# VectorE's expert chunks as max(h, -b), with their bias sent once through the second weights

## The chip, the cores and the metric

The kernel runs on the 8 cores of one Trainium2 chip, one sequence of the batch on each core, with no exchange between cores. The metric is the device time in microseconds of the slowest core; lower is better.

## The reference

One transformer block on `x` of shape (8, 512, 128), in float32: attention (16 heads of 8, causal) over a twice normalised input, then a layer of 8 experts with a top-2 gate.

```python
x = x + attn(layernorm(x), ...)          # attn adds its own input too
u = layernorm(x)
gate = u @ W_gate                        # 8 experts
mask = softmax(where(gate >= second_largest(gate), gate, -inf))
h = relu(einsum('bsd,edh->bseh', u, W1) + b1)     # hidden width 512
y = einsum('bseh,ehd->bsed', h, W2) + b2
x = x + (y * mask[..., None]).mean(axis=-2)
```

All experts are computed for all tokens, and the mask weighs them. A matmul of full float32 accuracy is made of three in the one-pass format fp32r: each operand is split into a rounded high part and the low part that is left, and low x high, high x low and high x high are summed in PSUM.

## The kernel before, in words

Everything of a sequence stays on its core. The order of work of each engine is a list written ahead (`tensor_plan`, `scalar_plan`, `vector_plan`, `pool_plan`); tables such as `TENSOR_AT`, `SCALAR_AT` and `VECTOR_AT` place single steps behind a head (t, h) of the attention, and `TENSOR_BY`, `VECTOR_BY` ahead of a chunk n of the experts. Each engine runs its list strictly in order, and semaphores join them.

**Attention** has 8 stages t (two halves of 256 tokens times four groups of four heads), four heads h each. For each head TensorE makes scores twice: once for the row maxima (`MX`, L1032, read by VectorE at L844), once transposed (`ST`, L1057, read by ScalarE's Exp at L719); then it multiplies with the values (`PV`, L1074). Between them lie small steps that use two or three "work" banks of PSUM in turn (`WORK_STEPS`): among them `B1T` at (4, 0), the transpose of b1 and b2 (L986, copied to `b_t` by ScalarE at L671), the transposes `NT` and `AT` (L971), and the output projection `WO` at (6, 0) (L1091). A step may take a work bank once the step that had it last is read (`bank_free`). Meanwhile the weights arrive in `w_raw` in eight pieces, ScalarE or VectorE makes `w_hi` (L731, L852), and GpSimd `w_lo` (L644).

**Experts.** `SUMS` lists 14 sums (expert, tokens), for experts 0 to 4 once per half, for 5 and 6 over all 512 tokens, for 7 once per half. Each has C = 4 chunks of 128 hidden units, so NCH = 56 chunks n. TensorE computes `L1(n)` (L1125 to L1127, three matmuls) ten chunks ahead of `L2(n)` (L1143, L1144, L1146, which add into one of two sum banks). Between the two, the hidden values are made twice from PSUM: `HID` writes the rounded `h_hi` (ScalarE L757, VectorE L932) and the full `hr` (ScalarE L761, VectorE L936), each as relu(h + b). `HL` (`hidden_lo`, L537) then subtracts them to `h_lo`, from SBUF to SBUF, on GpSimd or VectorE. Which engine does what:

```python
LO_ON = ["vector" if n % 4 == 1 else "gpsimd" for n in range(NCH)]
HID_ON = ["vector" if n < FILL or n % 4 == 3 else "scalar" for n in range(NCH)]   # FILL = 6
```

That is 19 chunks of `HID` on VectorE and 37 on ScalarE; 14 of `HL` on VectorE and 42 on GpSimd. A PSUM bank of `L1` is free again when both parts of `HID` are made.

**Sum and mask.** `CB(n)` on VectorE adds b2 to a finished sum, multiplies with the mask row of its expert (L951) and adds up (L955); L2 of sum n + 2 waits for it. The masks of a half of the tokens come by this chain: the norm of the attention's result (`WO`, `X1` L871 to L882, GpSimd L648, `XN2` L888), its transpose `X2T` (L971, ScalarE L739, L740), the gate `GT` (L1102, L901 to L908), `GE` (L745, L916 to L922), the transpose `MKT` (L1108, copied by ScalarE at L749), then SyncE stores them (L575) and loads them back broadcast to all partitions (L583: 256 KB for experts 0 and 1 into `junk`, 768 KB for the rest). For the first half this happens during the end of attention, for the second half during the experts. `OT` (L971, L959) transposes and adds the residual at the end.

Of the kernel before, what the change touches and what calls it, by code (L numbers as in the profile page):

```python
# [19 lines left out]
P = 128  # L20
# [12 lines left out]
HALF = S // 2  # L33
# [30 lines left out]

LO_ON = ["vector" if n % 4 == 1 else "gpsimd" for n in range(NCH)]
HID_ON = ["vector" if n < FILL or n % 4 == 3 else "scalar" for n in range(NCH)]


# [30 lines left out]
def slots():  # L99

    at, m = [], HG + LEAD
    for n, heads in enumerate(MX_HEADS):
# [14 lines left out]
             ("B1T",): (4, 0), ("QS", 7): (4, 1), ("AT", 0): (5, 3), ("X2T", 0): (6, 3), ("GE", 0): (7, 0)}  # L117
VECTOR_AT = {("KP", 1): (0, 2), ("VP", 0): (0, 3), ("QP", 1): (0, 3), ("VP", 1): (1, 2), ("X1", 0, 0): (6, 0),
             ("X1", 0, 1): (6, 0), ("X1", 0, 2): (6, 0), ("X1", 0, 3): (6, 0), ("XN2", 0): (6, 3), ("X2L", 0): (6, 3),
# [14 lines left out]

TENSOR_BY = {("NT", 7): 0, ("AT", 1): 2, ("WO", 1): 3, ("X2T", 1): 8, ("GT", 1): 10, ("MKT", 1): 15}
SCALAR_BY = {("AT", 1): 11, ("X2T", 1): 17, ("GE", 1): 22, ("MKT", 1): 27}
VECTOR_BY = {("NT", 7): 7, ("X1", 1, 0): 12, ("X1", 1, 1): 12, ("X1", 1, 2): 13, ("X1", 1, 3): 13, ("XN2", 1): 14,
             ("X2L", 1): 17, ("GT", 1): 19, ("GE", 1): 20}
POOL_BY = {("X1", 1): 8}
# [126 lines left out]

WORK_STEPS = ("B1T", "YT", "KP", "QP", "VP", "KS", "QS", "NMT", "NT", "AT", "WO", "X2T", "GT", "MKT", "OT")
WORK_AT = {s: n for n, s in enumerate(s for s in PE_PLAN if s[0] in WORK_STEPS)}
# [26 lines left out]
def moe_block_kernel(nc, x, ln_w, ln_b, wqkv, wo, w_gate, w1, b1, w2, b2, out):  # L295
# [7 lines left out]
    with ExitStack() as ctx:  # L303
# [147 lines left out]
        l1_filled = sem("l1_filled")  # L451
        h_lo_ready = {engine: sem(f"h_lo_ready_{engine}") for engine in ("gpsimd", "vector")}
        hidden_ready = {engine: sem(f"hidden_ready_{engine}") for engine in ("scalar", "vector")}
# [65 lines left out]
        def lo_done(n):  # L519

            return h_lo_ready[LO_ON[n]], LO_ON[:n + 1].count(LO_ON[n])

# [8 lines left out]
        def hidden_lo(eng, engine, n):  # L531
# [125 lines left out]
        def _(act):  # L657
# [3 lines left out]
            def one(step):  # L661
# [106 lines left out]
        def _(dve):  # L768
            v = nc.vector

            def one(step):
# [153 lines left out]
                elif k == "HID":  # L925
# [40 lines left out]
        def _(pe):  # L966
# [7 lines left out]
            def one(step):  # L974
# [212 lines left out]
```

## Time and profile before

| what | us |
|---|---|
| median of the three runs | 126.93 |
| the three runs | 126.19, 126.93, 129.76 |
| the profiled execution: its time | 125.36 |
| the profiled execution: span of its slowest core (core 4) | 123.6 |
| spans of the eight cores | 120.2 to 123.6 |

The span runs from the first to the last instruction of a core; the execution's own time is 1.8 us more. All times in rows are microseconds from the span's start. Attention fills roughly the first 60 us, the first six chunks overlap its last stage, and the experts last from there to about 119 us.

### The profile page before, as it was taken

To read this page: it belongs to the slowest core of one execution; us is meant where nothing else is said; L and a number is where in the kernel's file an instruction comes from. 1 tells how busy PE (TensorE), PEld (TensorE's weight loads), DVE (VectorE), ACT (ScalarE), POOL (GpSimd) and SP (SyncE) were. 2 spreads that over 40 slices of the span, in tenths; PEclk is the share of its full clock that TensorE was granted. 3 is DMA by queue.
4 is the path that set the end of the run, shared out by engine and by line. 5 is a ranking of instruction groups with operands and counts; after the bars stand their busy time and mean duration, and the time that the engine had idled before them with its cause. 6 is when DMAs were issued, how large, how long until landed. Compare 5 with 4: busy or idle time off the path is not lost.

```text
span 123.6 us, 2762 instructions; the slowest of 8 cores (120.2 to 123.6 us)
## 1 busy us (share of the span) xinstructions
PE 110.0 (89%) x847; PEld 91.7 (74%) x847; DVE 99.4 (80%) x299; ACT 79.0 (64%) x186; POOL 89.8 (73%) x115
## 2 busy tenths in 40 slices
PE   4879989999999699999799999889798499999971
PEld 4767779886877457756667889689797488988860
DVE  5596979777999487796887768999991699899981
ACT  2215658866967877687575577795799368976200
POOL 7399939788878566648426825979999599999800
PEclk9999999999999999999999999999999999999998
DMA  2530010134643516150150257000019900000002
GB/s 85 134 129 0 11 35 11 48 102 131 200 123 100 156 38 152 27 166 0 23 152 3 34 104 185 22 0 3 11 33 63 229 14 0 0 5 0 0 0 85
DMA packets 10429, 8.07 MB, mean 65 GB/s; under 512 B 1144, under 2 KB 9392, under 8 KB 10416
## 3 DMA queue, kind: packets, MB, share of 16 engines
q1 hardware_dynamic: 9984, 7.71, 25.3%
q10 hardware_dynamic: 432, 0.20, 0.6%
q8 instruction: 7, 0.11, 0.4%
q14 instruction: 6, 0.05, 0.2%
HBM read 6.84 MB, written 0.28 MB: 58 GB/s over the span
## 4 chain that ended last, share of the span: by engine, by line
PE 65%; DVE 10%; DMA 8%; issue 7%; ACT 6%; SPq 2%; POOL 1%; ACTq 0%
PE pv_ps L1074 8%; PE shared L1032 7%; PE st_ps L1057 6%; PE shared L1125 5%; DMA w_raw<-in_w_dram 5%; PE shared L1127 4%; PE shared L1126 4%; PE pv_ps L1143 3%; PE pv_ps L1146 3%; DMA early<-in_x_dram 3%; PE pv_ps L1144 3%; PE st_ps L1146 2%; PE st_ps L1144 2%; PE st_ps L1143 2%; PE shared L971 2%
## 5 line engine op out<-in xcount | busy, mean ns | idle before, releaser
L844 DVE CUSTOM_DVE_ANT_0 junk<-shared,mask 128x128 f32<-128x128 f32 (+1 forms) x64 | 28.8, 488 | 6.9 <-PE shared L1032 5.1
L719 ACT ACTIVATE p<-st_ps 128x384 f32<-128x384 f32 (+1 forms) x48 | 24.4, 528 | 6.7 <-PE st_ps L1057 6.4
L638 POOL TENSOR_SCALAR_AFFINE_SELECT p<-p 128x256 f32<-128x256 f32 x32 | 13.4, 428 | 12.7 <-ACT p L719 12.6
L644 POOL TENSOR_TENSOR w_lo<-w_raw,w_hi 128x512 fp32r<-128x512 f32 x16 | 20.7, 1295 | 1.8 <-ACT w_hi L731 1.4
L1032 PE MATMUL shared<-kz,q 128*128 128x128 f32 (+1 forms) x64 | 20.4, 369 | 0.7 <-DVE qn L844 0.5
L1057 PE MATMUL st_ps<-q,kz 128*128 128x256 f32 x96 | 19.1, 281 | 0.0
L1057 PEld LDWEIGHTS st_ps<-q,kz 128*128 128x128 f32 x96 | 15.7, 189 | 3.2 <-ACT p L719 1.2
L537 POOL TENSOR_TENSOR kz<-p,kz 128x256 fp32r<-128x256 f32 (+1 forms) x15 | 14.7, 995 | 2.8 <-DVE p L936 2.8
L1125 PE MATMUL shared<-x,w_lo 128*128 128x256 f32 (+1 forms) x44 | 14.0, 318 | 2.1 <-DVE p L936 1.5
L1032 PEld LDWEIGHTS shared<-kz,q 128*128 128x128 f32 x64 | 10.6, 189 | 5.2 <-issue 3.9
L757 ACT ACTIVATE kz<-shared,b_t 128x256 fp32r<-128x256 f32 (+1 forms) x17 | 8.6, 503 | 8.8 <-PE shared L1127 8.8
L1074 PE MATMUL pv_ps<-p,v_op 128*32 128x256 f32 (+1 forms) x192 | 13.0, 354 | 0.4 <-ACT o_sb L726 0.4
L1127 PE MATMUL shared<-x,w_hi 128*128 128x256 f32 (+1 forms) x44 | 13.0, 295 | 0.0
L1126 PE MATMUL shared<-x,w_hi 128*128 128x256 f32 (+1 forms) x44 | 13.0, 294 | 0.0
L537 POOL TENSOR_TENSOR kq<-p,q 128x256 fp32r<-128x256 f32 (+1 forms) x12 | 11.2, 954 | 1.7 <-DVE p L936 1.7
L537 POOL TENSOR_TENSOR kz<-early,kz 128x256 fp32r<-128x256 f32 x15 | 12.3, 841 | 0.0
L1125 PEld LDWEIGHTS shared<-x,w_lo 128*128 128x128 f32 x44 | 8.3, 188 | 3.6 <-DVE p L936 2.3
L955 DVE TENSOR_TENSOR attn<-attn,o_sb 128x256 f32<-128x256 f32 (+1 forms) x12 | 8.7, 727 | 0.4
L761 ACT ACTIVATE p<-shared,b_t 128x256 f32<-128x256 f32 (+1 forms) x17 | 9.0, 531 | 0.0
L1126 PEld LDWEIGHTS shared<-x,w_hi 128*128 128x128 f32 x44 | 8.3, 189 | 0.2
L982 PE MATMUL st_ps<-ident 128*128 128x128 f32 x34 | 7.0, 377 | 1.6 <-POOL ident L598 1.6
L1127 PEld LDWEIGHTS shared<-x,w_hi 128*128 128x128 f32 x44 | 8.3, 188 | 0.2
(143 smaller groups left out, 303.3 us busy)
## 6 DMA issues: line engine op xcount, KB each, us to landing
w_raw<-in_w_dram SPq DMA_DIRECT2D x8, 512.0 KB, 4.5
p<-masks SPq DMA_DIRECT2D x2, 768.0 KB, 9.1
kz<-x SPq DMA_DIRECT2D x24, 32.0 KB, 1.9
junk<-masks SPq DMA_DIRECT2D x2, 256.0 KB, 6.5
early<-in_x_dram SPq DMA_DIRECT2D x2, 128.0 KB, 3.2
out_dram<-xr SPq DMA_DIRECT2D x2, 128.0 KB, 1.9
wqkv_s<-in_wqkv_dram ACTq DMA_DIRECT2D x1, 192.0 KB, 3.1
wo_s<-in_wo_dram SPq DMA_DIRECT2D x1, 64.0 KB, 3.4
```

The source lines that it names most:

```text
L537: engine.tensor_tensor(h_lo[n % RING][:, 0:tokens], hr[n % RING][:, 0:tokens], h_hi[n % RING][:, 0:tokens].bitcast(F32), ALU.subtract).the ...
L638: g.affine_select(out=v, in_=v, compare_op=ALU.is_ge, fill=0.0, base=0, pattern=[[0, 2], [1, P]], channel_multiplier=-1).then_inc(p_masked, 1)
L644: g.tensor_tensor(w_lo[:, n, part], w_raw[:, at % WRAW, part], w_hi[:, n, part].bitcast(F32), ALU.subtract).then_inc(w_lo_ready, 1)
L719: a.activation(p[:, s % 2, h, 4 * u:4 * u + w // P, :].rearrange("p b q -> p (b q)"), st_ps[:, n % 2, 0:w], ACT.Exp, scale=scale).then_inc ...
L761: a.activation(hr[n % RING][:, 0:tokens], l1_banks[L1_BANK[n]][:, 0:tokens], ACT.Relu, bias=b_t[:, e * C + c:e * C + c + 1]).then_inc(hidd ...
L844: last = v.tensor_tensor_reduce(out=junk[:, n % 2, at:at + w], in0=bank_of(step)[:, at:at + w], in1=mask[:, S - w:S], op0=ALU.add, op1=ALU ...
L1032: last = t.matmul(bank_of(step)[:, at:at + w], q1[:, g, i * P:(i + 1) * P], kz[:, g, h, 0:w], start=True, stop=True)
L1057: last = t.matmul(st_ps[:, n % 2, at:at + tiles * P], kz[:, g, h, j * P:(j + 1) * P], q2[:, s % 2, first:first + tiles * P], start=True, s ...
L1074: last = t.matmul(pv_ps[R * h:R * h + R, s % 2, first:first + tiles * P], v_op[:, j, HG * g + h, :], p[:, s % 2, h, 4 * u + at // P:4 * u ...
L1125: t.matmul(bank, w1_of(w_lo, e, c), x2_hi[:, cols], start=True, stop=False)
L1126: t.matmul(bank, w1_of(w_hi, e, c), x2_lo[:, cols], start=False, stop=False)
L1127: t.matmul(bank, w1_of(w_hi, e, c), x2_hi[:, cols], start=False, stop=True).then_inc(l1_filled, 1)
```

## The change

VectorE no longer forms relu(h + b) for its 19 chunks. It uses relu(h + b) = max(h, -b) + b. The rounded part is max(h, -b) from PSUM; the low part is made by one instruction that reads PSUM again and subtracts the rounded part, so that neither `hr` nor `HL` is needed for these chunks. What is missing is W2 times b over these chunks, a column that is the same for all tokens of a half. TensorE computes it in four steps `BC` (two experts each): per chunk and half two matmuls with the 128x128 blocks w_lo and w_hi against b_t split in high and low (2 columns). They count 18, 8, 8 and 8 matmuls, 42 in all. VectorE adds the two columns and b2 to `b_sum`, which `CB` uses in place of b2. `BC` 0 stands behind head (5, 0), `BC` 1 behind (6, 0) ahead of `AT`/`WO`, `BC` 2 ahead of L2(0) behind `NT` 7, `BC` 3 ahead of L2(36). GpSimd now makes `HL` of all 37 chunks of ScalarE. `BC` takes its turn in the work banks, which shifts the turns of the later steps.

```diff
-LO_ON = ["vector" if n % 4 == 1 else "gpsimd" for n in range(NCH)]
+def shifted(e, half):
+    return [c for n, other, c, first, tokens in CHUNKS if HID_ON[C * n + c] == "vector" and other == e and first <= half * HALF < first + tokens]
...
 # TENSOR_AT:  + ("BC", 0): (5, 0), ("BC", 1): (6, 0)
 # VECTOR_AT:  + ("B1T",): (4, 1), ("BC", 0): (5, 0), ("BC", 1): (6, 0)      (ahead of X1)
 # TENSOR_BY:  + ("BC", 2): 0 (behind NT 7), ("BC", 3): 36
 # VECTOR_BY:  + ("BC", 2): 8, ("BC", 3): 47
...
-    plan += [("HL", n) for n in range(FILL - 1) if LO_ON[n] == "vector"] + [("NT", LAST - 1)]
+    plan += [("NT", LAST - 1)]
...
-        if 0 <= n - 1 < NCH and LO_ON[n - 1] == "vector":
-            plan.append(("HL", n - 1))
...
-        if LO_ON[n] == "gpsimd":
+        if HID_ON[n] == "scalar":
             plan.append(("HL", n))
...
@@ scalar, B1T
                     a.activation(b_t[:, :], bank_of(step)[:, 0:E * C + E], copy).then_inc(b_t_ready, 1)
+                    act.wait_ge(b_t_ready, 1)
+                    a.activation(b_parts[:, :, 0], b_t[:, 0:E * C], copy).then_inc(b_hi_ready, 1)
@@ vector
-                    v.tensor_scalar(h_hi..., l1_banks..., b_t[...], 0.0, ALU.add, ALU.max).then_inc(hidden_ready["vector"], 1)
-                    if n >= RING:
-                        dve.wait_ge(*lo_done(n - RING))
-                    v.tensor_scalar(hr..., l1_banks..., b_t[...], 0.0, ALU.add, ALU.max).then_inc(hidden_ready["vector"], 1)
-                elif k == "HL":
-                    hidden_lo(dve, v, step[1])
+                    v.tensor_scalar(h_hi..., l1_banks..., b_neg[...], None, ALU.max).then_inc(hidden_ready["vector"], 1)
+                    dve.wait_ge(*hi_done(n))
+                    v.scalar_tensor_tensor(out=h_lo..., in0=l1_banks..., scalar=b_neg[...], in1=h_hi...,
+                                           op0=ALU.max, op1=ALU.subtract).then_inc(hidden_ready["vector"], 1)
+                elif k == "B1T":
+                    dve.wait_ge(b_t_ready, 1)
+                    v.tensor_scalar(b_neg[:, :], b_t[:, 0:E * C], -1.0, None, ALU.mult).then_inc(b_neg_ready, 1)
+                    dve.wait_ge(b_hi_ready, 1)
+                    v.tensor_tensor(b_parts[:, :, 1], b_t[:, 0:E * C], b_parts[:, :, 0]..., ALU.subtract).then_inc(b_parts_ready, 1)
+                elif k == "BC":
+                    n = step[1]
+                    work_full(dve, step)
+                    v.tensor_reduce(b_sum[:, 2 * n:2 * n + 2, :], bank_of(step)[:, 0:8]..., X, ALU.add).then_inc(b_sum_read, 1)
+                    dve.wait_ge(b_sum_read, n + 1)
+                    v.tensor_tensor(b_sum[...], b_sum[...], b_t[:, E * C + 2 * n:...]..., ALU.add).then_inc(b_sum_ready, 1)
@@ CB
+                    dve.wait_ge(b_sum_ready, e // 2 + 1)
-                    v.scalar_tensor_tensor(..., scalar=b_t[:, E * C + e:E * C + e + 1], in1=mb[e][:, cols], ...)
+                    v.scalar_tensor_tensor(..., scalar=b_sum[:, e, first // HALF:first // HALF + 1], in1=mb[e][:, cols], ...)
@@ tensor
+                elif k == "BC":
+                    n = step[1]
+                    pe.wait_ge(b_parts_ready, 1)
+                    pe.wait_ge(w_lo_ready, split_of(E // 2 + n))
+                    for e in range(2 * n, 2 * n + 2):
+                        for half in range(2):
+                            at = 4 * (e % 2) + 2 * half
+                            for c in shifted(e, half):
+                                first, final = c == shifted(e, half)[0], c == shifted(e, half)[-1]
+                                t.matmul(bank[:, at:at + 2], w2_of(w_lo, e, c), b_parts[:, e * C + c, :], start=first, stop=False)
+                                last = t.matmul(bank[:, at:at + 2], w2_of(w_hi, e, c), b_parts[:, e * C + c, :], start=False, stop=final)
+                    last.then_inc(work_filled, 1)
```

## Rows read from the trace of the kernel before

**Rows 1.** The page: span, busy shares, and the chain that ended last by engine.

```profile
span 123.6 us, 2762 instructions; the slowest of 8 cores (120.2 to 123.6 us)
PE 110.0 (89%) x847; PEld 91.7 (74%) x847; DVE 99.4 (80%) x299; ACT 79.0 (64%) x186; POOL 89.8 (73%) x115
...
PE 65%; DVE 10%; DMA 8%; issue 7%; ACT 6%; SPq 2%; POOL 1%; ACTq 0%
```

**Rows 2.** Stretches, core 4: length, busy PE, PEld, DVE, ACT, POOL, clock, DMA.

```profile
45.64:51.85 6.21, 6.21 (x58) 4.30 (x59) 4.46 (x17) 4.11 (x9) 4.70 (x7) 1.00 0.35 87
70.40:87.80 17.40, 15.37 (x124) 14.35 (x123) 15.39 (x40) 13.50 (x37) 11.86 (x16) 1.00 0.25 56
97.40:119.40 22.00, 22.00 (x139) 19.83 (x140) 20.85 (x33) 12.92 (x26) 18.52 (x17) 1.00 0.07 21
```

**Rows 3.** The chain from the mask copy to L2(28), timeline of core 4.

```profile
87.80 0.36 ACT L749 ACTIVATE m_t<-shared 8x256 f32<-8x256 f32 x1
...
89.49 0.36 SPq L583 DMA_DIRECT2D junk<-masks  x1
...
96.84 0.48 DVE L951 SCALAR_TENSOR_TENSOR attn<-pv_ps,b_t,junk 128x256 f32<-128x256 f32 x1 [3.54 <-issue]
...
97.38 0.38 PE L1143 MATMUL pv_ps<-kz,w_lo 128*128 128x256 f32 x1 [1.99 <-DVE attn L951]
```

**Rows 4.** Core 2: its span, its mask load and its CB 5.

```profile
core 2: 120.2 us, clock 0.986
...
88.64 0.36 SPq L583 DMA_DIRECT2D junk<-masks  x1
...
92.36 0.47 DVE L951 SCALAR_TENSOR_TENSOR attn<-pv_ps,b_t,junk 128x256 f32<-128x256 f32 x1
```

**Rows 5.** VectorE's subtractions of `HL` by tile, from 66 us: busy us, mean ns.

```profile
L537 DVE TENSOR_TENSOR kz<-early,kz 128x256 fp32r<-128x256 f32 x5 | 5.7, 1140 | 0.0
L537 DVE TENSOR_TENSOR kz<-p,kz 128x256 fp32r<-128x256 f32 (+1 forms) x5 | 4.6, 912 | 0.0
L537 DVE TENSOR_TENSOR kq<-p,q 128x256 fp32r<-128x256 f32 (+1 forms) x4 | 3.1, 776 | 0.4 <-ACT p L761 0.4
```

**Rows 6.** VectorE from PSUM: a second part of `HID`, and L951.

```profile
L936 DVE TENSOR_SCALAR p<-shared,b_t 128x256 f32<-128x256 f32 x9 | 4.3, 473 | 0.0
...
L951 DVE SCALAR_TENSOR_TENSOR o_sb<-st_ps,b_t,p 128x256 f32<-128x256 f32 x4 | 1.9, 474 | 0.1
```

**Rows 7.** Matmuls with few columns: timeline; one weight load, from the page.

```profile
79.85 0.53 PEld L1102 LDWEIGHTS shared<-wg_s,x_t 128*128 128x128 f32 x4
79.97 0.51 PE L1102 MATMUL shared<-wg_s,x_t 128*128 128x8 f32 x4
80.33 0.36 PE L1143 MATMUL st_ps<-q,w_lo 128*128 128x256 f32 x1
...
L1125 PEld LDWEIGHTS shared<-x,w_lo 128*128 128x128 f32 x44 | 8.3, 188 | 3.6 <-DVE p L936 2.3
```

**Rows 8.** TensorE around the places of `BC` 0 and `BC` 1.

```profile
44.53 0.39 PE L1032 MATMUL shared<-kz,q 128*128 128x384 f32 x1
...
45.64 0.64 PE L1074 MATMUL pv_ps<-p,v_op 128*32 128x256 f32 x8 [0.26 <-ACT o_sb L726]
...
52.06 0.66 PE L1091 MATMUL shared<-wo_s,a_t 128*128 128x128 f32 x4
...
53.31 0.64 PE L1074 MATMUL pv_ps<-p,v_op 128*32 128x256 f32 x8 [0.18 <-ACT o_sb L726]
53.88 0.50 PE L1032 MATMUL shared<-kz,q 128*128 128x512 f32 x1
```

**Rows 9.** TensorE's stalls between NT 7 and the masks.

```profile
72.01 0.39 PE L1125 MATMUL shared<-x,w_lo 128*128 128x256 f32 x1 [0.28 <-DVE p L936]
...
77.93 0.41 PE L971 MATMUL shared<-ident,xr 128*128 128x128 f32 x2 [0.44 <-DVE xr L888]
...
83.55 0.38 PE L1125 MATMUL shared<-x,w_lo 128*128 128x256 f32 x1 [0.50 <-DVE p L936]
```

More of the change, by code:

```diff
@@ L117 @@
              ("B1T",): (4, 0), ("QS", 7): (4, 1), ("AT", 0): (5, 3), ("X2T", 0): (6, 3), ("GE", 0): (7, 0)}
-VECTOR_AT = {("KP", 1): (0, 2), ("VP", 0): (0, 3), ("QP", 1): (0, 3), ("VP", 1): (1, 2), ("X1", 0, 0): (6, 0),
+VECTOR_AT = {("B1T",): (4, 1), ("BC", 0): (5, 0), ("BC", 1): (6, 0), ("KP", 1): (0, 2), ("VP", 0): (0, 3), ("QP", 1): (0, 3), ("VP", 1): (1, 2), ("X1", 0, 0): (6, 0),
              ("X1", 0, 1): (6, 0), ("X1", 0, 2): (6, 0), ("X1", 0, 3): (6, 0), ("XN2", 0): (6, 3), ("X2L", 0): (6, 3),
@@ L133 @@
 MX_HEADS = [1, 1, 1, 1, 1, 1, 0, 2, 1, 1, 1, 1, 1, 1, 1, 1, 1, 1, 1, 1, 1, 1, 1, 1, 1, 1, 0, 0, 0, 0, 0, 0]
-TENSOR_BY = {("NT", 7): 0, ("AT", 1): 2, ("WO", 1): 3, ("X2T", 1): 8, ("GT", 1): 10, ("MKT", 1): 15}
+TENSOR_BY = {("NT", 7): 0, ("BC", 2): 0, ("AT", 1): 2, ("WO", 1): 3, ("X2T", 1): 8, ("GT", 1): 10, ("MKT", 1): 15, ("BC", 3): 36}
 SCALAR_BY = {("AT", 1): 11, ("X2T", 1): 17, ("GE", 1): 22, ("MKT", 1): 27}
-VECTOR_BY = {("NT", 7): 7, ("X1", 1, 0): 12, ("X1", 1, 1): 12, ("X1", 1, 2): 13, ("X1", 1, 3): 13, ("XN2", 1): 14,
-             ("X2L", 1): 17, ("GT", 1): 19, ("GE", 1): 20}
+VECTOR_BY = {("NT", 7): 7, ("BC", 2): 8, ("X1", 1, 0): 12, ("X1", 1, 1): 12, ("X1", 1, 2): 13, ("X1", 1, 3): 13, ("XN2", 1): 14,
+             ("X2L", 1): 17, ("GT", 1): 19, ("GE", 1): 20, ("BC", 3): 47}
 POOL_BY = {("X1", 1): 8}
@@ L265 @@
 PE_PLAN = tensor_plan()
-WORK_STEPS = ("B1T", "YT", "KP", "QP", "VP", "KS", "QS", "NMT", "NT", "AT", "WO", "X2T", "GT", "MKT", "OT")
+WORK_STEPS = ("B1T", "BC", "YT", "KP", "QP", "VP", "KS", "QS", "NMT", "NT", "AT", "WO", "X2T", "GT", "MKT", "OT")
 WORK_AT = {s: n for n, s in enumerate(s for s in PE_PLAN if s[0] in WORK_STEPS)}
@@ L331, in moe_block_kernel @@
         b_t = sb("b_t", [P, E * C + E])
+        b_neg = sb("b_neg", [P, E * C])
+        b_parts = sb("b_parts", [P, E * C, 2], F32R)
+        b_sum = sb("b_sum", [P, E, 2])
         w_raw = sb("w_raw", [P, WRAW, 2 * H])
@@ L407, in moe_block_kernel @@
         b_t_ready = sem("b_t_ready")
+        b_neg_ready = sem("b_neg_ready")
+        b_hi_ready = sem("b_hi_ready")
+        b_parts_ready = sem("b_parts_ready")
+        b_sum_read = sem("b_sum_read")
+        b_sum_ready = sem("b_sum_ready")
         work_filled = sem("work_filled")
@@ L451, in moe_block_kernel @@
         l1_filled = sem("l1_filled")
-        h_lo_ready = {engine: sem(f"h_lo_ready_{engine}") for engine in ("gpsimd", "vector")}
+        h_lo_ready = sem("h_lo_ready")
         hidden_ready = {engine: sem(f"hidden_ready_{engine}") for engine in ("scalar", "vector")}
@@ L485, in work_read @@
                 "B1T": (b_t_ready, 1),
+                "BC": (b_sum_read, n + 1),
                 "YT": (y_t_ready, n + 1),
@@ L519, in lo_done @@
         def lo_done(n):
-            return h_lo_ready[LO_ON[n]], LO_ON[:n + 1].count(LO_ON[n])
+            return (h_lo_ready, HID_ON[:n + 1].count("scalar")) if HID_ON[n] == "scalar" else hidden_done(n)
         def hi_done(n):
@@ L537, in hidden_lo @@
             engine.tensor_tensor(h_lo[n % RING][:, 0:tokens], hr[n % RING][:, 0:tokens], h_hi[n % RING][:, 0:tokens].bitcast(F32),
-                                 ALU.subtract).then_inc(h_lo_ready[LO_ON[n]], 1)
+                                 ALU.subtract).then_inc(h_lo_ready, 1)
         block = ctx.enter_context(nc.Block())
@@ L931, in one @@
                         dve.wait_ge(l2_done, n - RING + 1)
-                    v.tensor_scalar(h_hi[n % RING][:, 0:tokens], l1_banks[L1_BANK[n]][:, 0:tokens], b_t[:, e * C + c:e * C + c + 1], 0.0,
-                                    ALU.add, ALU.max).then_inc(hidden_ready["vector"], 1)
-                    if n >= RING:
-                        dve.wait_ge(*lo_done(n - RING))
-                    v.tensor_scalar(hr[n % RING][:, 0:tokens], l1_banks[L1_BANK[n]][:, 0:tokens], b_t[:, e * C + c:e * C + c + 1], 0.0,
-                                    ALU.add, ALU.max).then_inc(hidden_ready["vector"], 1)
-                elif k == "HL":
-                    hidden_lo(dve, v, step[1])
+                    v.tensor_scalar(h_hi[n % RING][:, 0:tokens], l1_banks[L1_BANK[n]][:, 0:tokens], b_neg[:, e * C + c:e * C + c + 1], None,
+                                    ALU.max).then_inc(hidden_ready["vector"], 1)
@@ new lines, in one @@
+                    dve.wait_ge(*hi_done(n))
+                    v.scalar_tensor_tensor(out=h_lo[n % RING][:, 0:tokens], in0=l1_banks[L1_BANK[n]][:, 0:tokens],
+                                           scalar=b_neg[:, e * C + c:e * C + c + 1], in1=h_hi[n % RING][:, 0:tokens].bitcast(F32),
+                                           op0=ALU.max, op1=ALU.subtract).then_inc(hidden_ready["vector"], 1)
[3 more added lines that the diff above has]
+                    dve.wait_ge(b_hi_ready, 1)
+                    v.tensor_tensor(b_parts[:, :, 1], b_t[:, 0:E * C], b_parts[:, :, 0].bitcast(F32), ALU.subtract).then_inc(b_parts_ready, 1)
+                elif k == "BC":
+                    n = step[1]
+                    work_full(dve, step)
+                    v.tensor_reduce(b_sum[:, 2 * n:2 * n + 2, :], bank_of(step)[:, 0:8].rearrange("p (e a b) -> p e a b", e=2, a=2),
+                                    X, ALU.add).then_inc(b_sum_read, 1)
+                    dve.wait_ge(b_sum_read, n + 1)
+                    v.tensor_tensor(b_sum[:, 2 * n:2 * n + 2, :], b_sum[:, 2 * n:2 * n + 2, :],
+                                    b_t[:, E * C + 2 * n:E * C + 2 * n + 2].rearrange("p (e a) -> p e a", a=1).broadcast_to([P, 2, 2]),
+                                    ALU.add).then_inc(b_sum_ready, 1)
@@ L950, in one @@
                         dve.wait_ge(y_ready, n)
-                    v.scalar_tensor_tensor(out=whole[:, cols], in0=sum_banks[n % 2][:, 0:tokens], scalar=b_t[:, E * C + e:E * C + e + 1],
+                    dve.wait_ge(b_sum_ready, e // 2 + 1)
+                    v.scalar_tensor_tensor(out=whole[:, cols], in0=sum_banks[n % 2][:, 0:tokens], scalar=b_sum[:, e, first // HALF:first // HALF + 1],
                                            in1=mb[e][:, cols], op0=ALU.add, op1=ALU.mult).then_inc(y_ready if e == 0 else masked_ready, 1)
```

2 rows, old and new, of the table TENSOR_AT are left out of this document.

## The prediction

> **What bounds the kernel now.** I read the page first. TensorE is busy for 89% of the span and holds 65% of the chain that ended last; VectorE is second with 80% busy and 10% of the chain [rows 1]. A share over the whole span can't tell what 13 us less on VectorE are worth, so I cut the span into stretches [rows 2]. In the attention from 45.64 to 51.85 TensorE is busy for all of the 6.21 us. From NT 7 (70.4) to ScalarE's copy of the second half's masks (87.8) it is busy for 15.37 of 17.40 us: it has stalls. In the tail from 97.4 to 119.4 it is busy for 22.00 of 22.00 us; VectorE's 20.85 us there lie beside it.
>
> Between the last two lies the one long stall. The timeline shows how it comes about [rows 3]: ScalarE copies the mask at 87.80, the broadcast load is issued at 89.49, VectorE's CB 5 starts at 96.84 after 3.54 us of idle time that no engine ended (so the load did, 7.35 us after its issue), and L2(28), which needs the sum bank that CB 5 reads, starts at 97.38 after 1.99 us of idle TensorE. From there 22 us of dense matmuls lead to the end. So the end of core 4 is: the time of the mask copy, plus a load of fixed length, plus the dense tail. Core 2 shows the counterpart: its load is issued at 88.64, its CB 5 starts at 92.36 without idle time, and its span is 120.2 us, 3.4 less [rows 4]. The slowest core sets the time, so the chain by way of the load counts.
>
> This gives three places where the change can act: TensorE's attention up to NT 7, the chain from NT 7 to the mask copy, and the tail. Between the mask copy and L2(28) nothing is gained but a longer wait.
>
> **What the change takes off VectorE.** 14 subtractions of `HL` go: 5.7 + 4.6 + 3.1 = 13.4 us of busy time [rows 5]. The second instruction of a chunk stays one from PSUM: the old form takes 473 ns; a scalar_tensor_tensor of PSUM and SBUF over the same 128x256 takes 474 ns (L951) [rows 6], so the 19 chunks cost the same. The new one waits for its predecessor's result; I estimate 0.1 us for that wait, 1.9 us in all. Bounds: 0 and 0.3 us each. About 11 us net are saved, beside TensorE; they count only where TensorE waits for VectorE. The `CB` gains a wait for `b_sum`, which is ready two chunks or more earlier by the plans: nothing. GpSimd has 37 instead of 42 subtractions, and no row shows TensorE waiting for it: nothing, at most its faster release. `B1T`'s three small instructions on ScalarE and VectorE fall at about 39 us, ahead of a wait of both for a weight load: nothing, and 0.4 us if that cover were gone.
>
> **What one matmul of `BC` costs.** The trace has no 128x128 weights in fp32r against 2 columns. The nearest is the gate: four matmuls with 8 columns start at 79.97 and the next one at 80.33, so 0.09 us each; their four weight loads take 0.53 us with 0.188 us for one alone, so (0.53 - 0.188)/3 = 0.114 us apart [rows 7]. The load sets the pace, not the columns. The lower bound is 0.07 us, from eight matmuls with 32-column weights (53.31 to 53.88) [rows 8]; the upper one 0.188 us, a load that nothing hides [rows 7]. I take 0.10, between the gate's two readings: 1.8, 0.8, 0.8 and 0.8 us for `BC` 0 to 3.
>
> The Trainium skill, TensorE: Matmul & The Clock Gate, section LDWEIGHTS (loading the stationary operand), gives a weight load the columns divided by 1.2 in ns, whatever the rows: 107 ns here, and 42 of them are an estimated 4.5 us. The gate's loads agree, being 0.114 us apart. The same page, section Weight-path perf modes, says that loads of 128 columns in a type other than FP32 are about twice as fast; if the chip took fp32r for such a type, the sum would be about 2.3 us for all four, and this result is the third rival below.
>
> **Attention.** `BC` 0 stands ahead of the matmul at 44.53. Behind it TensorE waited for ScalarE (the row at 45.64 shows 0.26 us of it); from 44.53 to 45.64 its work is about 0.4 us of 1.11, so up to 0.7 us of `BC` 0 fill gaps that were there, and 1.1 us are added. `BC` 1 comes ahead of L1091 at 52.06; the matmul at 53.31 waited 0.18 us for ScalarE, and its first weight load as much again, so 0.35 of 0.8 us are hidden and 0.45 are added [rows 8]. VectorE waits for `BC` 0 and 1 in its queue, with the row maxima of later heads behind it; these come six heads ahead of their use, and TensorE makes them behind `BC` anyway: nothing. The weight loads on the SyncE queue wait for GpSimd, which follows the exponentials and moves with them. Sum 1.55 us later at NT 7; bounds 0.7 (at 0.07 each) and 3.9 (at 0.188, with the same 1.05 us hidden).
>
> **NT 7 to the mask copy.** `BC` 2 adds 0.8 us. What VectorE's relief gives back are the stalls of TensorE: 17.40 - 15.37 = 2.03 us of the stretch have no matmul [rows 2]. Of these 0.28 at 72.01 and 0.50 at 83.55 end with VectorE's L936, the second part of a `HID` [rows 9]; the 0.44 us at 77.93 stay, because X2T waits for the norm, whose chain starts with the output projection and is not shortened. Of the 1.59 us besides it I take 0.3 for gaps of other causes, so about 1.27 us go and 0.8 come: 0.45 us less. Other stalls of VectorE's making (87.55) lie behind the mask copy and end in the wait for the load. Bounds: 0 less (the small steps on VectorE are late again) and 1.2 less (X2T's wait falls too).
>
> **Tail.** `BC` 3 goes ahead of L2(36), at about 105 us, in a stretch without a gap: all of its 0.8 us. Its weights' low part is made by GpSimd some 4 us earlier. Bounds 0.55 and 1.5.
>
> **Sum.** 1.55 - 0.45 + 0.8 = 1.9 us more on core 4: a span of 125.5 and, with the 1.8 us around it, an execution of 127.3 instead of 125.36. The median of the three runs is 126.93, but one of them, 129.76, lies far out; the other two have a mean of 126.56. I add the 1.9 us to that: 128.4 us. The bounds add up to 0.7 - 1.2 + 0.55 = 0.05 and 3.9 + 0 + 1.5 = 5.4 us.
>
> **Rivals.** First, the wait for the load falls away. If the load landed on all cores as on core 2 (3.7 us after its issue), the slowest core would run as core 2 does: 120.2 + 1.9 = 122.1 us, 1.5 less than now, or 125.1 us, and below 124.1 if VectorE's relief shortens dense stretches too. For it: cores differ by 3.4 us through this alone. Against it: the cores stay in step, all of their loads move together, and nothing in the change touches them.
>
> Second, slower by the full price: TensorE's 42 matmuls take 0.114 us (4.8 us), nothing of them is hidden, as ScalarE and VectorE idle meanwhile and are late afterwards, and only the 1.27 us of stalls return: 3.5 us more, 130.1 us. It decides as soon as the exponentials behind `BC` 0 start as much later as `BC` 0 lasts. For it: the chain behind 45.64 is TensorE alone. Against it: the gaps at 44.9 and 45.6 are there to be filled.
>
> Third, the small matmuls are cheap, at the lower bound of 0.07 us or below: 0.55 (attention, with 0.7 to 1.05 of 1.8 us hidden), -0.7, and 0.5 in the tail, 0.3 us more, 126.9 us.
>
> Fourth, the change doesn't relieve VectorE, because its new subtraction is as slow as the old one from SBUF (0.96 us): then stalls stay, and 2.4 + 0.8 = 3.2 us are added. The row of L951 speaks against it; I count it with the second.
>
> **How the numbers follow.** About 2% (2.5 us) is what a measurement of this kernel can tell from no change. The forecast has 0.50, with an own range of 127.0 to 129.4; 0.07 of it lie beyond 2%. The first rival has 0.18, of which 0.11 beyond 2%; the second and fourth 0.20, of which 0.19 beyond; the third 0.12, of which 0.03 beyond on the fast side, as cheap matmuls and a larger return may come together. That makes faster 0.14, same 0.60, slower 0.26. The range from 124.8 to 130.4 reaches to the first and the second rival.
>
> **What would show it.** Right: 18 matmuls of some 0.1 us apiece near 44.5 and PV behind them about 1.1 us later; no stall at L1125 for VectorE after NT 7; the mask copy 1.1 us later than 87.80; CB 5 still waiting for the load, with a longer idle time of VectorE and TensorE (about 3 us) ahead of it; a tail without gaps, 0.8 us longer. Wrong: a mask copy that is not later, a CB 5 without a wait on the slowest core, or gaps in the tail.

## The result, and the profile after

The changed kernel took 131.41 us (median of 4 runs, 131.09 to 134.8) where the kernel before took 126.59 beside it: a ratio of 1.038, 95% interval 1.029 to 1.047. It is slower by 4.8 us, more than twice the forecast, and outside its range. Here and below medians are of all executions, while ratios leave out those in which one die lags the other at a lower clock or the time is over 1.5% above the kernel's fastest. VectorE did get its relief: from 99.4 us of busy time [rows 1] to 92.2, and GpSimd from 89.8 to 83.0. TensorE gained 5.4 us of busy time, 110.0 to 115.4.

The page of the kernel after, core 2; the second line is the busy time by engine, then TensorE's granted clock in 40 slices of 3.2 us each, in tenths, and the chain that ended last.

```profile
span 128.5 us, 2842 instructions; the slowest of 8 cores (122.7 to 128.5 us)
...
PE 115.4 (90%) x889; PEld 97.0 (75%) x889; DVE 92.2 (72%) x295; ACT 79.5 (62%) x187; POOL 83.0 (65%) x110
...
PEclk9999999999999976999999999999999769999999
...
PE 59%; DMA 13%; issue 9%; DVE 7%; ACT 5%; SPq 2%; POOL 2%; DVEq 0%; POOLq 0%
```

The row to read is `PEclk`. The forecast never looked at it: in the kernel before no core has a digit below 9 between the first slices and the last. Here TensorE's clock falls twice, at about 46 us and at about 100 us. The first fall stands right behind `BC` 0, the second behind the wait for the mask load. The list of the cores shows that this is a matter of single cores:

```profile
core 2: 128.5 us, clock 0.973
core 3: 124.3 us, clock 0.996
...
core 5: 128.0 us, clock 0.982
core 6: 122.7 us, clock 1.000
core 7: 127.1 us, clock 0.960
```

Core 6 kept its full clock (2.4 GHz) to the end, and its span is 122.7 us. The same core had 120.5 us in the kernel before: 2.2 us more, close to the 1.9 of the forecast. Core 2's is 5.8 us longer. Cores 5 and 7 fell behind `BC` 0 as well. The slowest of eight sets the time.

Not every fall is `BC`'s. Core 4 falls at 61 us, 8 us behind `BC` 1 and 12 us ahead of `BC` 2 (73.01), and just behind gaps of TensorE around the first half's gate. A core of two kernels without `BC` does the same there. The clock rows of core 4, of core 7 of `e8_before_mask_alone` and of core 5 of `e12_no_bc_mask_alone`:

```profile
PEclk9999999999999999999869999999999999999996
...
PEclk9985999999999999999689999999999999999999
...
PEclk9985999999999999999769999999999899988998
```

**`BC` 0.** TensorE's timeline on core 2; its 18 matmuls have weights of 128x128 and two columns.

```profile
43.97 0.22 PE L1025 MATMUL shared<-b_parts,w_lo 128*128 128x2 f32 x1
44.05 0.25 PE L1026 MATMUL shared<-b_parts,w_hi 128*128 128x2 f32 x1
44.16 0.25 PE L1025 MATMUL shared<-b_parts,w_lo 128*128 128x2 f32 x1
...
45.84 0.25 PE L1026 MATMUL shared<-b_parts,w_hi 128*128 128x2 f32 x1
45.95 0.42 PE L1073 MATMUL shared<-kz,q 128*128 128x384 f32 x1
46.21 0.40 PE L1098 MATMUL st_ps<-q,kz 128*128 128x256 f32 x2
```

From 43.97 to 45.95 they take 1.98 us, 0.110 apiece. That is the pace of the weight loads, as the gate's were 0.114 apart [rows 7]. Then the stretches, with their columns as in [rows 2] (the clock is the number behind POOL's count). First core 2, then core 6:

```profile
43.97:45.95 1.98, 1.98 (x20) 1.98 (x20) 1.12 (x5) 0.96 (x3) 1.90 (x3) 1.00 0.00 0
45.95:50.40 4.45, 4.45 (x29) 2.73 (x28) 2.50 (x10) 2.20 (x4) 1.22 (x2) 0.62 0.42 120
...
43.97:45.95 1.98, 1.98 (x19) 1.98 (x19) 0.94 (x5) 0.69 (x3) 1.62 (x3) 1.00 0.04 15
45.95:50.40 4.45, 4.45 (x44) 2.95 (x42) 3.50 (x14) 3.10 (x7) 2.17 (x3) 1.00 0.46 122
```

TensorE counts as busy for all of both stretches on both cores. But behind `BC` 0 core 2 was granted 0.62 of the clock on average, so most of the stretch was at the lower level of 1.2 GHz, and started 29 matmuls where core 6 started 44. The two cores were 0.28 us apart behind `BC` 0 (45.67 and 45.95); at the next `NMT` step, L1082, they are 1.79 apart (49.16 and 50.95). So one fall cost 1.5 us. The busy share, 100% on both cores, says nothing of this: the profile counts the engine as busy, though only two columns pass through each weight block.

**The wait for the load.** Core 2's timeline:

```profile
90.86 0.36 ACT L763 ACTIVATE m_t<-shared 8x256 f32<-8x256 f32 x1
...
92.56 0.36 SPq L595 DMA_DIRECT2D junk<-masks  x1
...
99.39 0.48 DVE L979 SCALAR_TENSOR_TENSOR attn<-pv_ps,b_sum,junk 128x256 f32<-128x256 f32 x1 [4.77 <-DMA junk<-masks]
...
99.93 0.39 PE L1184 MATMUL pv_ps<-kz,w_lo 128*128 128x256 f32 x1 [2.58 <-DVE attn L979]
```

It is the chain of [rows 3] with longer idle times: VectorE 4.77 us for 3.54, TensorE 2.58 for 1.99. Then two stretches of the tail on core 2:

```profile
100.00:104.00 4.00, 4.00 (x22) 3.71 (x23) 2.73 (x6) 1.28 (x3) 2.38 (x4) 0.68 0.36 85
104.00:107.00 3.00, 3.00 (x16) 2.55 (x16) 0.91 (x2) 2.57 (x6) 1.80 (x2) 0.86 0.00 0
```

**Where the 4.9 us of span went.** The starts of the steps, from the timelines of the slowest core before (4) and after (2), and of core 6 in both:

| step | before, core 4 | after, core 2 | before, core 6 | after, core 6 |
|---|---|---|---|---|
| `NT` 7 | 70.28 | 73.36 | 69.62 | 71.57 |
| mask copy | 87.80 | 90.86 | 87.14 | 89.08 |
| load issued | 89.49 | 92.56 | 88.83 | 90.77 |
| `CB` 5 | 96.84 | 99.39 | 93.57 | 95.17 |
| L2(28) | 97.38 | 99.93 | 94.58 | 95.71 |
| last L2 | 119.07 | 123.98 | 115.98 | 118.20 |

On core 6, at full clock: 1.95 up to `NT` 7, nothing from there to the copy, 0.34 less from issue to `CB` 5, 0.47 less up to L2(28), 1.09 in the tail; sum 2.2. On the slowest cores: 3.08, 0, 0.5 less from issue to `CB` 5, and 2.36 in the tail. What stands above core 6's figures, 1.1 in front and 1.3 behind, is about the price of the two falls: an estimate of 2.4 us, from single executions of different cores.

### The profile page after: what moved, and what is told of

The parts are those of the page before. It is cut to its first block, busy times and chain, and to the rows that moved or that the text cites. A ratio compares the mean times of both kernels' runs of the same rounds, so it can differ in the third digit from the quotient of the medians.

```text
span 128.5 us, 2842 instructions; the slowest of 8 cores (122.7 to 128.5 us)
## 1 busy us (share of the span) xinstructions
PE 115.4 (90%) x889; PEld 97.0 (75%) x889; DVE 92.2 (72%) x295; ACT 79.5 (62%) x187; POOL 83.0 (65%) x110
## 4 chain that ended last, share of the span: by engine, by line
PE 59%; DMA 13%; issue 9%; DVE 7%; ACT 5%; SPq 2%; POOL 2%; DVEq 0%; POOLq 0%
PE shared L1073 8%; PE pv_ps L1115 7%; PE st_ps L1098 7%; DMA junk<-masks 5%; DMA w_raw<-in_w_dram 4%; PE shared L1166 3%; PE shared L1168 3%; DMA early<-in_x_dram 3%; PE shared L1167 3%; PE pv_ps L1184 2%; PE shared L999 2%; SPq L573 2%; PE pv_ps L1187 2%; PE pv_ps L1185 2%; PE st_ps L1184 2%
## 5 line engine op out<-in xcount | busy, mean ns | idle before, releaser
L1073 PE MATMUL shared<-kz,q 128*128 128x128 f32 (+1 forms) x64 | 21.0, 378 | 1.0 <-DVE qn L858 0.8
L1098 PEld LDWEIGHTS st_ps<-q,kz 128*128 128x128 f32 x96 | 16.3, 195 | 3.1 <-ACT p L733 1.3
L549 POOL TENSOR_TENSOR kz<-p,kz 128x256 fp32r<-128x256 f32 (+1 forms) x13 | 11.7, 914 | 6.4 <-ACT p L775 6.4
L1115 PE MATMUL pv_ps<-p,v_op 128*32 128x256 f32 (+1 forms) x192 | 13.5, 366 | 0.0
L1168 PE MATMUL shared<-x,w_hi 128*128 128x256 f32 (+1 forms) x44 | 13.3, 301 | 0.0
L1167 PE MATMUL shared<-x,w_hi 128*128 128x256 f32 (+1 forms) x44 | 13.2, 301 | 0.0
L549 POOL TENSOR_TENSOR kq<-p,q 128x256 fp32r<-128x256 f32 (+1 forms) x12 | 10.4, 890 | 1.0 <-ACT p L775 1.0
L946 DVE TENSOR_SCALAR kz<-shared,b_neg 128x256 fp32r<-128x256 f32 (+1 forms) x15 | 7.4, 495 | 4.8 <-PE shared L1168 4.7
L549 POOL TENSOR_TENSOR kz<-early,kz 128x256 fp32r<-128x256 f32 x12 | 9.2, 787 | 0.4 <-ACT early L775 0.2
L1184 PE MATMUL pv_ps<-kz,w_lo 128*128 128x256 f32 x20 | 6.1, 307 | 2.6 <-DVE attn L979 2.6
```

What stands on the lines that cost most here:

```text
L1073: last = t.matmul(bank_of(step)[:, at:at + w], q1[:, g, i * P:(i + 1) * P], kz[:, g, h, 0:w], start=True, stop=True)
L1098: last = t.matmul(st_ps[:, n % 2, at:at + tiles * P], kz[:, g, h, j * P:(j + 1) * P], q2[:, s % 2, first:first + tiles * P], start=True, s ...
L1115: last = t.matmul(pv_ps[R * h:R * h + R, s % 2, first:first + tiles * P], v_op[:, j, HG * g + h, :], p[:, s % 2, h, 4 * u + at // P:4 * u ...
L1167: t.matmul(bank, w1_of(w_hi, e, c), x2_lo[:, cols], start=False, stop=False)
L1168: t.matmul(bank, w1_of(w_hi, e, c), x2_hi[:, cols], start=False, stop=True).then_inc(l1_filled, 1)
L1184: t.matmul(bank, w2_of(w_lo, e, c), h, start=(c == 0), stop=False)
```

## The experiments

My theory after the result: two things add up, the matmuls of `BC` (some 3 us on every core, less VectorE's relief), and falls of the clock, behind `BC` and behind the longer wait for the masks, which hit another set of cores in every execution. Its rivals: the matmuls cost it all; the longer wait or the new turn of the work banks does; or the new form of VectorE costs something itself. Each ratio is to the kernel before on the same chip, 95% interval in brackets.

**The two halves of the change.** Without the 42 matmuls; W2 times b is left out of the result (the same holds for `e12_no_bc_mask_alone`):

```diff
 # TENSOR_AT, TENSOR_BY, WORK_STEPS: - ("BC", n)
-                    v.tensor_reduce(b_sum[:, 2 * n:2 * n + 2, :], bank_of(step)[:, 0:8]..., X, ALU.add)
+                    v.memset(b_sum[:, 2 * n:2 * n + 2, :], 0.0)
```

> The changed kernel without the 42 matmuls of BC: b_sum is b2 alone, so W2 times b is left out of the sums. Theory A (the loss is made by the matmuls of BC: their own time on TensorE, and a lower granted clock behind them): the loss is gone, 124.5 to 126.5 us against 126.6 before, and no core shows a lower clock near 46 us. Theory B (the loss is in VectorE's new form or in the changed order of the work banks and queues): still 129 us or more.

And the other half: the kernel before, with `B1T`'s and `BC`'s steps added and their sums unused.

```diff
+                elif k == "BC":      (on TensorE and VectorE, at the places of the kernel after)
```

> The kernel before with all steps of BC and B1T added, whose result nothing uses: VectorE's chunks and HL are as before. Theory A: slower than before by 42 x 0.11 = 4.6 us, partly hidden, and by the clock: 130 to 133 us, the same or up to 1.5 us above the changed kernel, as VectorE's relief is missing. Theory B: 126.6 to 128 us.

`e1_no_bc` took 126.68 us, 1.003 [0.999, 1.007]; `e3_before_plus_bc` 132.13, 1.044 [1.032, 1.056]. The matmuls alone cost what the change costs or a little more, and VectorE's relief alone gains nothing on the slowest core. Where did that gain go? In `e1_no_bc` the load is issued at 88.28 on core 2, 1.2 us earlier than on core 4 in [rows 3], but only 0.4 us earlier than on the same core in [rows 4]. Its timeline, core 2:

```profile
88.28 0.36 SPq L595 DMA_DIRECT2D junk<-masks  x1
...
95.49 0.48 DVE L977 SCALAR_TENSOR_TENSOR attn<-pv_ps,b_sum,junk 128x256 f32<-128x256 f32 x1 [5.14 <-DMA junk<-masks]
...
96.03 0.58 PE L1182 MATMUL pv_ps<-kz,w_lo 128*128 128x256 f32 x1 [3.29 <-DVE attn L977]
96.41 0.41 PE L1183 MATMUL pv_ps<-kz,w_hi 128*128 128x256 f32 x1
```

VectorE now waits 5.14 us, TensorE 3.29, and the matmul after the wait lasts 0.41 us, where the same form lasts 0.28 at full clock. Two stretches of two cores, first 3 (load issued at 88.09, `CB` 5 at 95.19), then 7 (87.43 and 91.58):

```profile
92.00:96.00 4.00, 0.73 (x6) 0.53 (x5) 0.81 (x2) 1.41 (x4) 4.00 (x6) 0.87 1.07 146
96.00:100.00 4.00, 4.00 (x18) 3.81 (x19) 2.34 (x6) 0.84 (x2) 1.80 (x3) 0.50 0.26 65
...
92.00:96.00 4.00, 4.00 (x28) 3.63 (x28) 3.68 (x9) 3.02 (x8) 4.00 (x6) 1.00 0.17 45
96.00:100.00 4.00, 4.00 (x25) 3.49 (x24) 2.19 (x5) 3.40 (x7) 4.00 (x4) 1.00 0.00 0
```

Core 3 did 0.73 us of work in 4, and then ran at 0.50, the lower level of 1.2 GHz, with 18 matmuls in 4 us where core 7, which hardly waited, had 25. Core 3's span is 124.7 us, core 7's 118.2. So the relief became a longer wait, as forecast, but the wait was not free: behind it the clock fell, on cores 0, 2 and 3. The length of the wait does not settle it alone: TensorE waited 2.32 us on core 0 and fell, and 3.21 us on core 5 without a fall. Core 5 then took 26.1 us from L2(28) (96.49) to its end, and core 3 29.0 us (from 95.73), which prices that fall at 2.9 us.

The Trainium skill, TensorE: Matmul & The Clock Gate, section HAM oscillation — how this bites in real kernels, describes this second case: waits for a DMA after which the engine starts again on the lower clock. The rows of core 3 agree, with 0.50 behind a wait. The falls behind `BC` 0 are another case: the rows there show no wait at all.

The spans of all cores in all timed executions help to separate the two parts. Taking only cores with a mean clock of 0.994 or more, the mean span is 121.17 us for the kernel before, 122.58 after, 119.82 for `e1_no_bc` and 124.13 for `e3_before_plus_bc`. By these means the matmuls cost about 2.8 to 3.0 us at full clock, and the change costs 1.4. VectorE's relief comes out as 1.35 us (119.82 - 121.17), but that overstates it: the cores form two groups, with a short and with a long wait for the load (in the trace of the kernel before 3.72 and 4.74 us from issue to `CB` 5 with spans of 120.2 and 120.5 us, and 5.81 to 7.37 us with 122.4 to 123.6), and `e1_no_bc` keeps fewer of the second at that clock (13 of 46 cores have a span above 121 us, where the kernel before has 31 of 58). Within the groups the relief is 0.8 us (118.83 for 119.63) and 0.2 us (122.33 for 122.51): next to nothing where the wait is long.

The share of cores that stayed at that clock is 58 of 104 before, 46 of 88 without `BC`, 8 of 40 after, and 9 of 40 in `e3_before_plus_bc`: the matmuls of `BC` bring falls. The count is coarse, as it also takes in falls at 8 to 12 us, which most kernels here have on some cores, with and without `BC`. Core 2 of the kernel before has such a one (mean clock 0.986), and the shortest span of its eight cores [rows 4].

**Do more columns keep the clock?** `BC` with 128 columns instead of 2, in the kernel after and in the kernel before:

```diff
-t.matmul(bank[:, at:at + 2], w2_of(w_lo, e, c), b_parts[:, e * C + c, :], ...)
+wide = b_parts[:, e * C + c:e * C + c + 1, :].broadcast_to([P, P // 2, 2])
+t.matmul(bank[:, at * P // 2:at * P // 2 + P], w2_of(w_lo, e, c), wide, ...)
```

> The changed kernel, each matmul of BC with 128 columns (the same two, 64 times over) instead of 2; the same result and the same number of weight loads. Theory A1 (the granted clock falls because the array has next to nothing to do during BC): the pace stays about 0.11 us apiece, the clock stays at its upper level behind BC 0 and BC 2, and the time falls from 131.4 to about 129. Theory A2 (the 42 matmuls' own time is the loss, the clock's falls are chance): 131 to 132 us, and clock falls as often as in the changed kernel.

> The run above with 128 columns in each added matmul. Theory A1: 2 us or more below the run above, no fall of the clock behind BC. Theory A2: equal to it within 0.7 us.

They took 130.05 us, 1.028 [1.019, 1.038], and 131.85, 1.024 [1.011, 1.037]. Both intervals overlap those with two columns, so the time alone shows no gain. The pace stayed: on core 6 of `e2_wide` the 18 matmuls of `BC` 0 take 2.00 us. The traces by core show more. In neither run does any of the eight cores fall behind `BC` 0. With two columns 12 of 24 cores do: 3 of the kernel after, 5 of `e3_before_plus_bc` and 4 of `e7_mask_alone` below. The two cores that fall near this place with 128 columns (core 2 of `e2_wide`, core 0 of `e4_before_plus_wide`) do so ahead of `BC` 0, behind a wait for ScalarE. Core 2 of `e2_wide`, its clock row and timeline:

```profile
PEclk9999999999999959999999999999999999999998
...
43.38 0.38 PE L1083 MATMUL shared<-q,ident_r 128*128 128x256 f32 x1 [2.14 <-ACT q L718]
...
47.30 0.41 PE L1026 MATMUL shared<-b_parts,w_lo 128*128 128x128 f32 x1
```

From 44 to 47 us its clock is 0.58, and behind `BC` 0 (49.61 to 54) it is 1.00 again. So the falls behind `BC` 0 hang on the few columns, as far as one profiled execution of each kernel can show. What they cost in the median stays within the noise here, since cores still fall elsewhere: at 60 to 67 us, ahead of `BC` 2, on cores 2, 5 and 7 of `e4_before_plus_wide`, and behind the wait for the masks on its core 6 and on core 1 of `e2_wide`. Over all timed executions 30 of 80 cores keep a mean clock of 0.994 or more with 128 columns, 17 of 80 with two.

**Fewer matmuls.** Each weight block used once for both halves, 26 matmuls (14, 4, 4, 4):

```diff
+cs = shifted(e, 0)[::-1]
+for c in cs:
+    both = c in shifted(e, 1)
+    cols = bank[:, at:at + (4 if both else 2)]
+    b = b_parts[:, e * C + c:e * C + c + 1, :].broadcast_to([P, 2, 2]) if both else b_parts[:, e * C + c, :]
```

> The changed kernel with each 128x128 block of the second weights used once in BC for both halves of the tokens: 26 matmuls (14, 4, 4, 4) instead of 42, the same result. Theory A (loss = the matmuls' own time plus clock falls behind a block of them): 16 x 0.11 = 1.8 us less, 129.0 to 130.3 us; the clock still falls behind BC 0 (14 matmuls) but not behind BC 2. A rival, that the loss is a fixed cost of inserting BC in these places (waits, banks): 131 us as before.

It took 129.26 us, 1.022 [1.014, 1.031]. Then in addition chunks 0, 1, 2, 4 and 5 in the old form, with `HL` on GpSimd, which leaves 16 matmuls:

```diff
+MAXED = [HID_ON[n] == "vector" and n % C == C - 1 for n in range(NCH)]
 # shifted, HL, lo_done and HID ask MAXED[n] in place of HID_ON[n] == "vector"
```

> The changed kernel, but chunks 0, 1, 2, 4 and 5 in the old form (relu twice, the subtraction on GpSimd), and BC once for both halves: 16 matmuls, four in each BC. Theory A: the loss by BC is 16 x 0.11 = 1.8 us and clock falls behind BC are as rare as in the kernel before; VectorE's relief stays: 126.5 to 128.5 us. Rival (the place counts, not the number): 129.5 us or more.

127.82 us, 1.009 [1.004, 1.014]. With 0, 16, 26 and 42 matmuls the ratio is 1.003, 1.009, 1.022 and 1.038: the cost follows the matmuls, so it is not the turn of the work banks (`e6_old_in_fill` keeps all four `BC` steps), nor the new instruction of VectorE (`e1_no_bc` keeps all of them). The clock now falls mostly behind the wait for the masks, on cores 0, 2, 3 and 6; core 4 falls at 43 us, ahead of its `BC` 0 and behind a wait of 1.94 us for ScalarE. With 26 matmuls no core falls behind `BC` 0, and 15 of 32 cores keep 0.994.

**The wait alone.** The two loads of the second half's masks are issued one behind the other, and share the DMA engines. Here the second, three times as large, waits for the first:

```diff
                     sp.dma_start(to[:, :, cols], source).then_inc(masks_loaded[half][part], 16)
+                    if half == 1 and part == 0:
+                        sp.wait_ge(masks_loaded[1][0], 16)
```

> The changed kernel; for the second half SyncE waits for the 256 KB load of the masks of experts 0 and 1 before it issues the 768 KB load of the rest. Theory C (the slowest core's end hangs on when the first load lands, and the two loads slow each other): the first load lands some 4 us after its issue instead of 7, the wait of CB 5 and of L2(28) shrinks, the clock doesn't fall behind it: 2 to 3 us less, 128.5 to 129.5 us. Rival (the load's time is set by the other cores' loads, or the second load is then late in its place): 131 us or more.

> The same edit to the kernel before. Theory C: 1.5 to 2.5 us less than 126.6. Rival: no change, or slower by a wait for the second load.

In the kernel after it gives 128.58 us, 1.020 [1.013, 1.027], and in the kernel before 125.84, 0.999 [0.995, 1.004]. Core 2 of `e7_mask_alone`:

```profile
91.15 0.36 SPq L595 DMA_DIRECT2D junk<-masks  x1
...
94.46 0.48 DVE L981 SCALAR_TENSOR_TENSOR attn<-pv_ps,b_sum,junk 128x256 f32<-128x256 f32 x1 [1.25 <-DMA junk<-masks]
```

Here `CB` 5 starts 3.31 us after the issue, not 6.83 as on the same core of the kernel after. Over the eight cores it is 3.31 to 5.62 us, where the kernel after has 4.40 to 6.83, and no core falls behind that wait any more. The falls behind `BC` 0 stay, on cores 0, 3, 4 and 6, and cores 2 and 7 fall at 60 to 65 us. The two causes are thus separate. In the kernel before, 1.5 to 2.5 us were expected and nothing measurable came. Its own wait brought no fall in the trace, and the slowest core of `e8_before_mask_alone` (7, 123.8 us) is one that fell at 59 us; beyond that it stays open.

**Both remedies.** The 16 matmuls of `e6_old_in_fill` with the load of `e7_mask_alone`; and `e1_no_bc` with that load:

> Old form in the first chunks, 16 matmuls in BC, and the first mask load alone. Theory (relief of 1.35 us on cores at full clock, 16 matmuls cost about 1 us, and the fall of the clock behind the mask wait goes with the shorter wait): 1.5 to 2.5 us less than the run with the old form in the first chunks, that is 0.985 to 0.995 of the time before. Rival (the mask wait isn't what those cores lose): 1.005 or more.

> The run without BC (W2 times b is left out) and with the first mask load alone. Theory C (VectorE's relief was eaten by the longer wait for the load and the clock's fall behind it): 122.5 to 124.5 us, 0.97 to 0.985 of the time before. Rival (the relief is worth nothing on the path): 125.5 us or more.

`e9_old_in_fill_mask_alone` took 125.51 us, 0.980 [0.970, 0.990]; `e12_no_bc_mask_alone` 125.58, 0.984 [0.974, 0.994]. Both are clearly faster than the kernel after. Against the kernel before the gain is small and its size is not shown: the ratios rest on the two shortest executions of seven and of six, and by the medians of all executions (126.23 for the kernel before) both are only 0.5 to 0.6% faster. `e12_no_bc_mask_alone` stays above the 122.5 to 124.5 us expected of it, and its cores 3 and 4 still fall behind the wait (TensorE waits 2.11 and 2.12 us). That VectorE's relief pays once the wait is shortened is thus suggested, not shown.

**`BC` 0 at another place.** Behind head (4, 2), where TensorE stalls on its way, in the version of 16 matmuls and in the kernel after:

```diff
-("BC", 0): (5, 0)      in TENSOR_AT and VECTOR_AT
+("BC", 0): (4, 2)
```

> The same with BC 0 behind head (4, 2), where TensorE waits a microsecond for ScalarE. Theory (four matmuls, 0.45 us, fit into a wait): up to 0.4 us less than the run above, and no fall of the clock at BC 0. Rival: no difference, as 0.4 us don't show.

> The changed kernel with only BC 0 (18 matmuls) moved behind head (4, 2), into TensorE's wait at 41 us. If TensorE's time is what counts, 1 us of the 2.0 us hides there: about 130.3 us. If the clock is what counts, the stretch without full work is now 2 us as before but with the wait gone, so that fewer cores fall: 129 to 130 us. If it falls as often (wait and small matmuls add up to one idle stretch), 131 us or more.

126.64 us, 0.999 [0.994, 1.004], and 130.99, 1.036 [1.028, 1.044]. No gain from either. In `e11_bc0_in_stall` the clock falls behind `BC` 0, between 43 and 49 us, on cores 0, 1, 2, 3, 6 and 7: six of eight, where the kernels with `BC` 0 in its first place had three to five. Whether the stall beside it is why, one trace does not show. `e10_same_bc0_in_stall` shows no such fall. Its median lies 1.1 us above that of `e9_old_in_fill_mask_alone`; in both runs the single executions differ by over 4.5 us, and the difference is open.

## Why the prediction missed

**The step that failed** is the one under "What bounds the kernel now": that between the mask copy and L2(28) "nothing is gained but a longer wait", and with it that all work keeps its price, so that TensorE's time is the sum of what its instructions last in [rows 2] and [rows 7]. All stretches of [rows 2] have a granted clock of 1.00, and no term and no rival let it move. On the slowest core about 2.4 of the 4.9 us are the lower clock (the estimate above). The second rival, at 130.1 us, was the nearest, but for another reason: it laid the excess on the matmuls' full price.

**The matmul of `BC`**: 0.110 us measured, 0.10 taken; its bounds held it, and the reading that the load sets the pace was right: `e2_wide` keeps 0.11 us with 64 times the columns. `BC` 2 takes 0.90 us for 0.8 (core 6, 71.70 to 72.60).

**Attention**: `NT` 7 comes 1.95 us later at full clock, 1.55 were forecast. Too much of `BC` 0 was called hidden: from the last ST matmul ahead of it to PV it went from 1.39 to 2.85 us, 1.46 more instead of 1.1.

**`NT` 7 to the mask copy**: 0.45 us less forecast, 0 measured. The return was right, the cost was not. The same stretch on core 2 after, to be read beside [rows 2]:

```profile
73.36:90.86 17.50, 16.71 (x141) 16.14 (x140) 14.62 (x40) 13.62 (x36) 11.87 (x16) 1.00 0.24 57
```

TensorE's idle time went from 2.03 to 0.79 us, so 1.24 came back for the forecast 1.27. But its busy time rose from 15.49 us (counted from the start of `NT` 7 at 70.28, 0.12 us ahead of the stretch in [rows 2]) to 16.71, by 1.22, of which `BC` 2 is 0.9; the other 0.3 I have not located. The stalls of [rows 9] that ended with VectorE's second part of `HID` are gone, as forecast. Two others, 0.44 and 0.35 us, stay with steps of the norm and the gate.

**VectorE's new instruction** costs as little as L951 said, and the wait ahead of it is small. VectorE's groups, core 2: busy us, mean ns, idle time ahead.

```profile
L949 DVE SCALAR_TENSOR_TENSOR kz<-shared,b_neg,kz 128x256 fp32r<-128x256 f32 x14 | 6.8, 484 | 0.5
L946 DVE TENSOR_SCALAR kz<-shared,b_neg 128x256 fp32r<-128x256 f32 x14 | 6.7, 476 | 2.6 <-PE shared L1168 2.5
```

484 ns for the 474 of [rows 6], and 0.5 us of idle time for 14 of them, where 0.1 us each had been taken. The fourth rival is refuted by this row. VectorE's busy time fell by 7.2 us all the same, not by the 13.4 of the subtractions or the "about 11 us net" of the prediction: the added small instructions of `B1T` and `BC` on VectorE, for which it took nothing, last 2.4 us, and the rest I have not located.

**Load and tail**: the load took 6.83 us to `CB` 5 instead of 7.35, so the slowest core was helped by 0.5, as the first rival had in part. The tail has no gaps and is 1.09 us longer at full clock, of which `BC` 3 is the forecast 0.8; on core 2 it is 2.36.

At full clock, then, the forecast was close in sum: 2.2 us on core 6 and 1.4 in the means over the timed executions, for 1.9; part of that is luck: on core 6 attention, the stretch behind `NT` 7 and the tail came out 0.4, 0.45 and 0.3 us above their terms, and 0.8 us came back between the issue of the load and L2(28), for which nothing was taken. It missed what a new kind of work and a longer wait do to the clock of the work behind them.

## What to carry to other kernels

Price a matmul with few columns by its weight load, and use each weight block once for all that needs it; 128 columns kept the pace of 2. Ask of every edit to a dense TensorE kernel what the granted clock does behind it: read it by core and by stretch, also where the busy share is 100%, since one core that falls sets the time of eight. And before an engine is relieved, look at what the relief runs into: ahead of a wait for a load it mostly lengthens the wait, behind which the clock may fall as well. Shortening that wait took those falls away in three of the four traces with it that had the change; what it gains in time, beyond the kernel after, was too small to be shown.

## What the runs showed of the hardware

- 18 matmuls of two columns, 0.110 us apart, were followed by a granted clock of 0.62 over 4.45 us on one core and of 1.00 on another, in the same execution. With 128 columns at the same pace no core of 16 fell behind them (`e2_wide`, `e4_before_plus_wide`).
- Behind a stretch with 0.73 us of matmuls in 4.00 the clock was 0.50 (core 3 of `e1_no_bc`). Of single waits of TensorE, one of 1.95 us was followed by a fall (core 3 of `e11_bc0_in_stall`) and one of 3.21 us was not (core 5 of `e1_no_bc`).
- A broadcast load issued with another one three times its size reached its user 6.83 us after its issue, and 3.31 us when the other waited for it (core 2 of the kernel after and of `e7_mask_alone`; over all cores 4.40 to 6.83 and 3.31 to 5.62).
- In the four versions `e9_old_in_fill_mask_alone` to `e12_no_bc_mask_alone`, all run on another chip than `e1_no_bc` to `e8_before_mask_alone`, cores 4 to 7 show a further figure of the clock in the tail, and cores 0 to 3 do not. Core 7 of `e12_no_bc_mask_alone`:

```profile
96.00:100.00 4.00, 4.00 (x24) 3.60 (x23) 1.61 (x4) 2.85 (x6) 4.00 (x5) 0.81 0.47 164
```

It is neither of the two levels, and stands at 0.81 over whole stretches. It seems to belong to that chip and not to these versions: in 17 executions of the kernel before on it, none of cores 4 to 7 has a mean clock of 0.994 or more, where 29 of 52 had on the other chip. What it costs was not tried.
